# A fused transformer block on eight cores: another order of the attention units, masks bank by bank, and the second tile's copies in the wait for the root

## The chip, the cores and the metric

The kernel runs on all 8 cores of one Trainium2 chip, with no exchange between them. The time is the device time of the slowest core, in microseconds (us). A core has five engines, each with its own in-order queue: TensorE (PE: matrix products into the eight banks of PSUM), VectorE (DVE), ScalarE (ACT), GpSimd (POOL) and SyncE (SP, which only issues DMA here). They meet by semaphores.

## The reference

One transformer block over x of 2048 rows and 128 columns, without a batch:

```
x = x + layernorm(attention(layernorm(x)))
x = x + layernorm(ffn(layernorm(x)))

attention: 16 heads of 8 columns, q, k, v with bias, rotary turning of q and k,
           scores * 1/sqrt(8), causal mask, softmax, weighted sum of v, Wo and bias
ffn:       h = silu(x w1 s) * (x w2 s); h = gelu(h h1 s); h = gelu(h h2 s); h w3 s
           (ternary weights, 128 -> 512 -> 512 -> 512 -> 128)
```

## The kernel before

Each core computes 256 of the 2048 rows, every eighth one, as two tiles of 128 (the first tile holds the early rows, the second the late ones). Keys and values of all rows are computed on every core. So there are three stages.

**Prologue**, to about 35 us of the span: norm, projections and rotary turning of all keys, values and own queries.

**Attention**, to about 99 us. It runs in eight *units*. A unit (g, j) is a group g of four heads and one tile j of queries. A unit of the first tile (j = 0) sees half of the keys and is called short here, one of the second (j = 1) sees all and is called long. Each unit has four steps:

- *Maxima.* TensorE multiplies queries and keys into one PSUM bank at a time (a *score block*, line 626; a block on the diagonal gets a mask product first, line 599), and VectorE takes the block's row maximum (line 1173). A short unit has 6 blocks, a long one 14. Blocks come in pairs, one for each half of TensorE's rows. A ring of three banks holds them: a block waits until VectorE has released the one three places ahead.
- *Negation.* When the last maximum is in, TensorE turns the maxima (line 631) and VectorE subtracts them (line 1184) inside the packed queries, so that scores come out shifted.
- *Scores.* For each *slot* (a pair of key tiles; 4 in a short unit, 8 in a long one) TensorE makes transposed scores (line 675), ScalarE their exponential (line 910), and GpSimd cuts the diagonal (line 1022). Four slots of a unit are cut; their widths fall from 8 query blocks to 2.
- *Weighted sums.* TensorE adds up weights times values over the unit's slots (line 699), ScalarE copies the sum (line 901), TensorE turns it (line 636), VectorE normalises it (lines 1192 and 1194).

When all four units of a tile are through, the *end chain* of that tile follows: turn (640), output projection (657 for the bias, 645), then on VectorE its statistics (1124, 1126, 1128), a root on GpSimd (1028), the residual sum with its own statistics (1147 on; called the tile's first sum here), a second root, the normed rows (1161), their turning on TensorE (648) and two copies, a high and a low part (1210, 1212), that feed the next stage. Idle TensorE is given warm-up matmuls (line 594) in this time.

**Feed-forward**, from about 107 us: four layers of products on both tiles together, then the last norm and the output.

All queues between prologue and feed-forward are written out by `schedule()`, a planner in plain Python that runs when the kernel is built. It keeps a rough clock for each engine and picks what TensorE does next by an urgency with twelve weights `W`; the orders of the other engines follow from that. `ORDER` lists the units. `SIDE_BY_SIDE_FROM` is the first unit whose two diagonal masks are issued next to each other, with the two products behind them; in units before that, mask and product of one block stand together, bank by bank. `fill(n, s)` issues n warm-up matmuls. Among the end chain's entries `proj` is the projection with its statistics, `ln1` the first sum, `ln2` the normed rows and `turn` the turning with its copies.

Of the kernel before, what the change touches and what calls it, by code (L numbers as in the profile page):

```python
# [44 lines left out]
MRING = 3  # L45
# [10 lines left out]
KEYS_PACKED = PACK["one_rows"].stop  # L56


ORDER = [(0, 0), (0, 1), (1, 1), (2, 1), (3, 1), (1, 0), (2, 0), (3, 0)]
KEYS_LOAD = [CH, T // OWN, T, T]  # L60
FIRST_UNITS = 1

# [1 line left out]
def key_slots(j):  # L64

    return HBLOCKS * (j + 1) // KPS
# [10 lines left out]
def on_diagonal(j, kp):  # L77
    return KPS * kp >= HBLOCKS * j
# [1 line left out]

FILL_GAP = 0.15
DELAY = 2
SIDE_BY_SIDE_FROM = 5
SLOTS = [(u, g, j, kp) for u, (g, j) in enumerate(ORDER) for kp in range(key_slots(j))]
LAST_SLOT = [max(s for s, e in enumerate(SLOTS) if e[0] == u) for u in range(len(ORDER))]
CUTS = [s for s, (u, g, j, kp) in enumerate(SLOTS) if on_diagonal(j, kp)]
# [5 lines left out]
def pieces(u):  # L92

    g, j = ORDER[u]
    return [("max", u, t, c, p) for t in range(HMT * j, HMT * (j + 1)) for c in range(t + 1) for p in range(PAIRS_G)]
# [5 lines left out]
def norm_before(j):  # L101

    return max(u for u, o in enumerate(ORDER) if o[1] == j)

# [1 line left out]
VECTOR_ONLY = ("ln1", "ln2")  # L106


W = (0.405, 0, 4.317, 12.364, 0.087, 4.996, 10.85, 0, 3, 0.161, 0.109, 0.088)


def schedule():

    enter = {"column": 0.2, "row": 0.095, "full": 0.095}
    hop = 0.19
# [3 lines left out]
    t = {"pe": 0.0, "dve": 0.0, "act": 0.0, "pool": 0.0}  # L119
    pe, dve, act, pool = [], [], [], []  # L120
    maxima = list(pieces(0)) + [("neg", 0)]
    for u in range(1, len(ORDER)):
        behind = DELAY if u > 1 else 0
        maxima += pieces(u)[:behind] + ([("neg", u - 1)] if u > 1 else []) + pieces(u)[behind:]
    maxima.append(("neg", len(ORDER) - 1))
    turns = []
    free, banks = [0.0] * MRING, [0.0] * SRING
    exp_end, pv_end, max_end, neg_row = {}, {}, {}, {}
    st = pv = mx_at = ring = copied = rstds = halves = 0
    o_free, mode, last_max = 0.0, "row", None  # L130
# [13 lines left out]
    def moments(end):  # L144
        nonlocal rstds
        fill(end)
        t["pool"] = max(t["pool"], end + hop) + 0.6
        pool.append(("rstd", rstds))
        rstds += 1
        return t["pool"] + hop  # L150

    def follow(e, end):
        kind, x = e[0], e[1]
        if kind == "norm" and x in (norm_before(1), norm_before(0)):
            turns.append((end + hop, ("aturn", ORDER[x][1])))
        elif kind == "aturn":
            turns.append((end + hop, ("proj", x)))
        elif kind in ("proj", "ln1"):
            later.append((moments(end), ("ln1" if kind == "proj" else "ln2", x)))
        elif kind == "ln2":  # L160
            turns.append((end + hop, ("turn", x)))

    def level(e):
        if e[0] == "norm":
            last = any(f[1] == ("norm", norm_before(0)) for f in turns)
            return 1 if ORDER[e[1]][1] == 1 else 0 if last else 2
        return 0 if e[1] == 0 or e[0] == "turn" else 1

    while mx_at < len(FIRST):
        e = maxima[mx_at]  # L170
# [7 lines left out]
    free = [t["dve"]] * MRING  # L178
    later = []
    while pv < len(SLOTS) or turns or later:  # L180
        while later and later[0][0] <= t["dve"]:
            e = later.pop(0)[1]
            t["dve"] += 0.4 if e[0] == "ln2" else 1.3
            dve.append(e)
            follow(e, t["dve"])
        found = []
        held = ("proj", 0) in dve and ("ln2", 0) not in dve
        if turns and not held:
# [2 lines left out]
        if mx_at < len(maxima):  # L191
            e = maxima[mx_at]
            if e[0] == "max" and e[2] == e[3] and e[4] == 0 and e[1] >= SIDE_BY_SIDE_FROM:
                found.append((max(free[ring % MRING], free[(ring + 1) % MRING]), "max"))
# [13 lines left out]
                found.append((ready, "pv"))  # L208
        if not found:
            t["dve"] = max(t["dve"], later[0][0])  # L210
            count = int((t["dve"] - t["pe"]) / 0.215)
            if count > 0:
                pe.append(("fill", count, st))
                t["pe"] += 0.215 * count
            continue

        def form(kind):
            return ("column" if kind == "pv" else
                    "row" if kind == "st" or (kind == "max" and maxima[mx_at][0] == "max") else "full")

        def urgency(f):

            beside = f[1] == "max" and maxima[mx_at][0] == "max" and last_max is not None
            start = max(f[0], last_max if beside else t["pe"])
            waits = {"turn": (0.0, W[11], W[0])[level(turns[0][1])] if turns else 0.0, "max": W[1] if t["dve"] < start + W[2] else W[3],
                     "st": W[4] if t["act"] < start + W[5] else W[6], "pv": W[7] if st - pv >= W[8] else W[9]}
            return start + waits[f[1]] + W[10] * (form(f[1]) != mode)

        ready, kind = min(found, key=urgency)
        gap = max(ready, t["pe"]) - t["pe"]  # L230
        if gap >= FILL_GAP and t["pe"] >= banks[st % SRING] and not (kind == "max" and last_max is not None):
            pe.append(("fill", max(1, int((gap - 0.1) / 0.215)), st))
            t["pe"] += 0.215 * pe[-1][1]
            mode = "full"
        wanted = form(kind)
        if mode != wanted:
            t["pe"] += enter[wanted]
        mode = wanted
        if kind == "max" and maxima[mx_at][0] == "max":
            e = maxima[mx_at]  # L240
            mx_at += 1
            start = max(ready, t["pe"] if last_max is None else last_max)
            if e[2] == e[3] and (e[1] < SIDE_BY_SIDE_FROM or e[4] == 0):
                start += column * CH
# [11 lines left out]
        if kind in ("turn", "max"):  # L256
            e = turns.pop(0)[1] if kind == "turn" else maxima[mx_at]
# [43 lines left out]


PE_ORDER, DVE_ORDER, ACT_ORDER, POOL_ORDER = schedule()
RING_INDEX = {}
_at = 0
# [11 lines left out]
def block_kernel(nc, x_in, own_in, pack_in, wo_in, cos_in, sin_in, maskb_in, bo_in, s3_in,  # L317
# [5 lines left out]
    with ctx:  # L323
# [203 lines left out]
        def _(pe):  # L527
# [68 lines left out]
            def masked(n, p):  # L596

                rows = slice(HALF * p, HALF * (p + 1))
                nc.tensor.matmul(ring_tile(n), maskb[rows, 0:P], maskb[rows, P:], start=True, stop=False)  # L599

            def ring_entry(e):
# [4 lines left out]
                if kind == "max":  # L606
# [10 lines left out]
                    if c == t:  # L617
                        pe.wait_ge(mask_loaded, 16)
                        if u < SIDE_BY_SIDE_FROM:
                            masked(n, p)  # L620
# [745 lines left out]
```

## Time and profile before

| | |
|---|---|
| median of 3 runs | 129.70 us (129.62 to 129.72) |
| the profiled execution | 129.55 us |
| its span on the slowest core | 127.8 us (the eight cores: 126.5 to 127.8) |
| busy, share of the span | PE 94%, DVE 70%, ACT 54%, POOL 50% |
| chain that ended last, by engine | PE 82%, DVE 7%, ACT 4%, issue 3% |
| row maxima on VectorE | 80, 50.2 us busy |
| warm-up matmuls | 75 weight loads, 70 of them recorded as products, 20.3 us busy |

A share is an average over stages that have different limits; TensorE's matmuls overlap, and its warm-ups count as busy. The span runs from the first to the last instruction of the slowest core; 1.75 us of the execution's time lie around it.

### The profile page before, as it was taken

The page shows a single profiled execution, that of the slowest core. Times are in us where ns is not written, and L with a number is a line of the kernel's source. Part 1 is how long each engine was busy: PE and PEld are TensorE (multiplying, and loading weights), DVE is VectorE, ACT ScalarE, POOL GpSimd, SP SyncE. Part 2 cuts the span into 40 slices and gives each one's busy share as a digit, 9 for nine tenths or more (in the row PEclk, how much of TensorE's full clock was granted, in tenths as well). Part 3 has the DMA queues.
Part 4 walks back from the last instruction along what each step waited for, and adds up shares of the span by engine and source line. Part 5 has one row for each costly group of instructions (what it writes and reads, how often), then busy time and mean ns, then how long its engine had stood idle before and what let it go on. Part 6 is the DMA issues. An engine that isn't in the chain of part 4 may idle for free.

```text
span 127.8 us, 3658 instructions; the slowest of 8 cores (126.5 to 127.8 us)
## 1 busy us (share of the span) xinstructions
PE 119.6 (94%) x1410; PEld 84.0 (66%) x1415; DVE 89.6 (70%) x225; ACT 68.7 (54%) x122; POOL 64.2 (50%) x116
## 2 busy tenths in 40 slices
PE   5999999999899999999999999999999998999970
PEld 2344477366666455777777785788786545999960
DVE  0166799689888998999889897869726654813142
ACT  1263368963873009839826855958565401849130
POOL 8548715503309999679559949346247130000011
PEclk9999999999999999999999999999999999999997
DMA  2899997243426899735340000000000000000001
GB/s 72 144 264 130 260 227 233 41 87 82 92 112 163 131 187 154 111 92 103 87 135 14 5 0 5 3 5 0 5 5 0 0 0 5 0 0 0 0 5 41
DMA packets 5490, 9.59 MB, mean 75 GB/s; under 512 B 865, under 2 KB 2402, under 8 KB 5282
## 3 DMA queue, kind: packets, MB, share of 16 engines
q1 hardware_dynamic: 5474, 9.36, 33.8%
q8 instruction: 12, 0.20, 0.7%
q14 instruction: 4, 0.03, 0.1%
HBM read 6.86 MB, written 0.13 MB: 55 GB/s over the span
## 4 chain that ended last, share of the span: by engine, by line
PE 82%; DVE 7%; ACT 4%; issue 3%; POOL 1%; POOLq 1%; DVEq 0%; ACTq 0%
PE PS L594 14%; PE PS L699 14%; PE PS L626 12%; PE PS L675 10%; PE PS L783 9%; PE PS L546 6%; PE PS L599 4%; ACT PR L910 4%; PE PS L775 3%; DVE mpart L1173 2%; PE PS L631 2%; PE PS L587 2%; PE PS L575 2%; PE PS L537 1%; DVE K L1120 1%
## 5 line engine op out<-in xcount | busy, mean ns | idle before, releaser
L1173 DVE TENSOR_REDUCE mpart<-PS 128x1 f32<-128x512 f32 x80 | 50.2, 684 | 5.1 <-PE PS L626 4.9
L910 ACT ACTIVATE PR<-PS 128x1024 f32<-128x1024 f32 (+3 forms) x48 | 36.7, 811 | 20.0 <-PE PS L675 19.5
L626 PE MATMUL PS<-KP,QB 64*128 64x512 f32 x80 | 30.5, 522 | 0.2
L1022 POOL TENSOR_SCALAR_AFFINE_SELECT PR<-PR 128x64 f32<-128x64 f32 x64 | 14.7, 258 | 19.2 <-ACT PR L910 19.0
L594 PE MATMUL PS<-warm 128*128 128x512 bf16 x70 | 20.3, 426 | 1.5 <-POOL warm L946 1.4
L699 PE MATMUL PS<-PR,values 128*32 128x128 f32 (+7 forms) x768 | 21.4, 246 | 0.2
L675 PE MATMUL PS<-QB,KP 64*128 64x256 f32 (+3 forms) x192 | 20.4, 281 | 0.6 <-ACT PR L910 0.5
L675 PEld LDWEIGHTS PS<-QB,KP 64*128 64x128 f32 x192 | 17.3, 185 | 4.0 <-ACT PR L910 2.4
L699 PEld LDWEIGHTS PS<-PR,values 128*32 128x32 f32 x768 | 15.9, 110 | 5.4 <-issue 3.2
L1028 POOL TENSOR_TENSOR rstd<-var,nhalf 128x1 f32<-128x1 f32 x6 | 3.4, 570 | 24.2 <-DVE var L1128 24.2
L594 PEld LDWEIGHTS PS<-warm 128*128 128x128 bf16 x75 | 7.8, 108 | 10.8 <-issue 4.6
L626 PEld LDWEIGHTS PS<-KP,QB 64*128 64x128 f32 x80 | 11.6, 189 | 4.8 <-DVE mpart L1173 1.8
L1013 POOL TENSOR_SCALAR h_high<-h 128x512 fp32r<-128x512 f32 x8 | 11.9, 1489 | 0.0
L961 POOL TENSOR_TENSOR Klow<-K,Khigh 128x512 fp32r<-128x512 f32 x4 | 5.1, 1274 | 11.9 <-ACT Khigh L833 11.9
L1009 POOL TENSOR_TENSOR h_low<-h,h_high 128x512 fp32r<-128x512 f32 x8 | 10.2, 1278 | 0.5
L599 PE MATMUL PS<-maskb 64*128 64x512 bf16 x32 | 9.0, 386 | 0.4 <-DVE mpart L1173 0.3
L1052 DVE BATCH_NORM_STATS2 stats<-X 128x6 f32<-128x128 f32 x16 | 3.5, 279 | 6.8 <-DMA X<-in_x 6.8
L546 PE MATMUL PS<-XT,pack 128*128 128x512 f32 x16 | 7.8, 611 | 0.3 <-ACT XT L818 0.3
L845 ACT ACTIVATE XN<-X,nmr,rstd 128x128 f32<-128x128 f32 x12 | 5.1, 484 | 3.0 <-DVE nmr L1066 2.9
L966 POOL MEMSET KP<- 128x2048 f32 x3 | 5.4, 1803 | 1.4 <-DVE XN L1069 1.4
L924 ACT ACTIVATE silu<-PS,pack 128x256 f32<-128x256 f32 x4 | 1.9, 475 | 7.5 <-PE PS L775 7.5
L956 POOL TENSOR_TENSOR rstd<-var,nhalf 128x4 f32<-128x4 f32 x4 | 4.0, 1012 | 3.2 <-DVE var L1059 3.0
(119 smaller groups left out, 175.4 us busy)
## 6 DMA issues: line engine op xcount, KB each, us to landing
h<-in_h SPq DMA_DIRECT2D x8, 256.0 KB, 2.8
X<-in_x SPq DMA_DIRECT2D x4, 256.0 KB, 7.9
cos<-in_cos SPq DMA_DIRECT2D x4, 256.0 KB, 9.2
sin<-in_sin SPq DMA_DIRECT2D x4, 256.0 KB, 8.1
KP<-Khigh SPq DMA_DIRECT2D x8, 128.0 KB, 4.2
w<-in_w SPq DMA_DIRECT2D x1, 512.0 KB, 7.6
KP<-Khigh SPq DMA_DIRECT2D x8, 64.0 KB, 2.4
KP<-Klow SPq DMA_DIRECT2D x4, 128.0 KB, 4.4
```

What stands on the lines that cost most here:

```text
L546: last = nc.tensor.matmul(PS[:, bank_of(k) + a, :], const("wk")[:, a * C:(a + 1) * C], XT[:, cols_of(k)], start=True, stop=True)
L594: nc.tensor.matmul(PS[:, bank, :], warm[:, 0:P], warm[:, :], start=True, stop=True)
L599: nc.tensor.matmul(ring_tile(n), maskb[rows, 0:P], maskb[rows, P:], start=True, stop=False)
L626: last = nc.tensor.matmul(tile, queries, KP[rows, g, c * CH:(c + 1) * CH], start=(c < t), stop=True)
L675: last = nc.tensor.matmul(PS[:, SBANK + PAIRS_G * (s % SRING) + p, at:at + blocks * PAIR_COLS], KP[rows, g, kt * P:(kt + 1) * P], QB[rows, ...
L699: last = nc.tensor.matmul(PS[SLOT * h:SLOT * (h + 1), OB, q0:P], values[:, first:first + SLOT], weights, start=(kt == 0), stop=(kt == HBLO ...
L783: return nc.tensor.matmul(PS[:, bank + m, 0:ROWS], weights[w][:, k, m * P:(m + 1) * P], inputs[x][:, k, :], start=(k == 0 and n == 0), sto ...
L910: nc.scalar.activation(PR[:, s % PRING, :, :, :].rearrange("p m (k b) c -> p (m k) (b c)", k=KPS)[:, :, 0:width], PS[:, bank:bank + PAIRS_ ...
L1009: nc.gpsimd.tensor_tensor(parts[1][:, k, :], whole_w[:, k, :], parts[0][:, k, :], ALU.subtract).then_inc(w_split, 1)
L1013: nc.gpsimd.tensor_scalar(parts[0][:, k, :], whole_w[:, k, :], 1.0, None, ALU.mult).then_inc(w_high, 1)
L1022: nc.gpsimd.affine_select(out=edge, in_=edge, pattern=[[0, PAIRS_G], [0, PAIR], [CORES, STEP]], base=CORES - 1, channel_multiplier=-1, com ...
L1173: nc.vector.tensor_reduce(dst, tile, AX.X, ALU.max).then_inc(ring_used, 1)
```

## The change

Only constants and `schedule()` change. The eight units are reordered: short units first and second and two short ones last, instead of one first and three last. Masks are issued bank by bank in every unit. The planner's weights are others. In the end chain the planner may put the second tile's turning and copies right behind the first tile's first sum, ahead of its normed rows; it subtracts 0.6 from the warm-ups that precede such a wait; and behind the last weighted slot it counts warm-ups more sparingly.

```diff
-ORDER = [(0, 0), (0, 1), (1, 1), (2, 1), (3, 1), (1, 0), (2, 0), (3, 0)]
+ORDER = [(0, 0), (1, 0), (0, 1), (1, 1), (2, 1), (3, 1), (2, 0), (3, 0)]
...
-SIDE_BY_SIDE_FROM = 5
+SIDE_BY_SIDE_FROM = 8
...
-W = (0.405, 0, 4.317, 12.364, 0.087, 4.996, 10.85, 0, 3, 0.161, 0.109, 0.088)
+W = (0.219, 0, 5.54, 15.235, 0.077, 5.533, 7.07, 0, 3, 0.173, 0.101, 0.094)
...
             follow(e, t["dve"])
+            waiting = [f for f in turns if f[1] == ("turn", 1)]
+            if e == ("ln1", 0) and waiting:
+                turns.remove(waiting[0])
+                pe.append(("turn", 1))
+                dve.append(("turn", 1))
+                t["dve"] += 0.6
+                free[ring % MRING] = t["dve"] + hop
+                ring += 1
...
-            count = int((t["dve"] - t["pe"]) / 0.215)
+            count = int((t["dve"] - t["pe"] - 0.6) / 0.215)
...
-            pe.append(("fill", max(1, int((gap - 0.1) / 0.215)), st))
-            t["pe"] += 0.215 * pe[-1][1]
-            mode = "full"
+            count = max(1, int((gap - 0.1) / 0.215)) if pv < len(SLOTS) else (
+                0 if pe[-1][0] == "fill" else int((gap - 0.45) / 0.215))
+            if count:
+                pe.append(("fill", count, st))
+                t["pe"] += 0.215 * count
+                mode = "full"
```

What this makes of the queues is seen in three places. Eleven lines are added to the file ahead of the kernel's body, so line 626 of before is 637 of the changed one, and so on.

The first is TensorE around the second unit's negation (`identr,mx`), a long unit before; `warm` are warm-ups, `KP,QB` score blocks, `maskb` masks. Before:

```order
L594 MATMUL PS<-warm 128x512
L599 MATMUL PS<-maskb 128x512
L626 MATMUL PS<-KP,QB 128x512
L599 MATMUL PS<-maskb 128x512
L626 MATMUL PS<-KP,QB 128x512
L594 MATMUL PS<-warm 128x512
L626 MATMUL PS<-KP,QB 128x512 x2
L594 MATMUL PS<-warm 128x512 x2
L631 MATMUL PS<-identr,mx 128x128 x2
L594 MATMUL PS<-warm 128x512
```

The same place of the changed kernel, where the second unit is a short one (`PR,values` are weighted sums, `QB,KP` scores):

```order
L637 MATMUL PS<-KP,QB 128x512
L710 MATMUL PS<-PR,values 32x128 x4
L710 MATMUL PS<-PR,values 32x112 x4
L710 MATMUL PS<-PR,values 32x96 x4
L710 MATMUL PS<-PR,values 32x80 x4
L637 MATMUL PS<-KP,QB 128x512
L642 MATMUL PS<-identr,mx 128x128 x2
L637 MATMUL PS<-KP,QB 128x512
L710 MATMUL PS<-PR,values 32x64 x4
L710 MATMUL PS<-PR,values 32x48 x4
```

The negation has moved ahead, among the first unit's weighted sums, and no warm-ups stand around it.

The second place is TensorE between the last two negations of the changed kernel, which are those of two short units; the weighted sums are those of the last long unit:

```order
L642 MATMUL PS<-identr,mx 128x128 x2
L710 MATMUL PS<-PR,values 32x128 x16
L637 MATMUL PS<-KP,QB 128x512 x2
L610 MATMUL PS<-maskb 128x512
L637 MATMUL PS<-KP,QB 128x512
L686 MATMUL PS<-QB,KP 128x256 x4
L686 MATMUL PS<-QB,KP 128x192 x4
L710 MATMUL PS<-PR,values 32x128 x16
L610 MATMUL PS<-maskb 128x512
L637 MATMUL PS<-KP,QB 128x512
L686 MATMUL PS<-QB,KP 128x128 x4
L647 MATMUL PS<-pack,OT 128x128
```

Behind the last row come two more weighted slots of the long unit and the last negation, so that nine slots of scores and ten of weighted sums are left by then; before, five and eight were. Before, both masks of a pair stood together there.

The third place is VectorE in the end chain, from the first tile's turned sum (`aT`) on. Before:

```order
L1199 TENSOR_SCALAR aT<-PS,pack 128x128
L1161 TENSOR_SCALAR yn<-Xown,mv,rstd 128x128
L1135 TENSOR_SCALAR x<-Xown,shift 128x128
L1124 BN_STATS stats<-PS 128x6
L1126 BN_AGGR mv<-stats 128x2
L1128 TENSOR_SCALAR var<-mv 128x1
L1147 SCALAR_TENSOR_TENSOR Xown<-PS,rstd,Xown 128x128
...
L1161 TENSOR_SCALAR yn<-Xown,mv,rstd 128x128
L1210 CAST XT_high<-PS 128x128
L1212 TENSOR_TENSOR XT_low<-PS,XT_high 128x128
```

And in the changed kernel (`yb` marks the second tile):

```order
L1210 TENSOR_SCALAR aT<-PS,pack 128x128
L1158 SCALAR_TENSOR_TENSOR Xown<-yb,rstd,Xown 128x128
L1161 TENSOR_TENSOR shift<-mv,rstd 128x1
L1135 BN_STATS stats<-Xown 128x6
L1137 BN_AGGR mv<-stats 128x2
L1139 TENSOR_SCALAR var<-mv 128x1
L1135 BN_STATS stats<-PS 128x6
...
L1221 CAST XT_high<-PS 128x128
L1223 TENSOR_TENSOR XT_low<-PS,XT_high 128x128
L1172 TENSOR_SCALAR yn<-Xown,mv,rstd 128x128
L1221 CAST XT_high<-PS 128x128
```

The second tile's first sum has moved from a place ahead of the last normalisation to one behind the turned sum, its normed rows from there to behind the first tile's statistics, and its copies from behind the first tile's normed rows to ahead of them.

## Rows read from the trace of the kernel before

**Rows 1.** Windows: length, busy time (and instructions) of each engine, PEclk, DMA share, GB/s.

```profile
45.57:75.62 30.05, 29.86 (x483) 21.93 (x482) 27.80 (x51) 18.91 (x25) 23.93 (x35) 1.00 0.45 90
75.62:92.42 16.80, 16.27 (x352) 12.60 (x352) 13.59 (x30) 11.81 (x18) 9.01 (x25) 1.00 0.01 3
```

**Rows 2.** VectorE's groups, 36.16 to 92.9: busy, mean ns | idle before, releaser.

```profile
L1173 DVE TENSOR_REDUCE mpart<-PS 128x1 f32<-128x512 f32 x74 | 46.4, 684 | 5.1 <-PE PS L626 4.9
L1184 DVE SCALAR_TENSOR_TENSOR QB<-PS,QB 128x256 fp32r<-128x256 f32 x8 | 3.3, 419 | 1.6 <-PE PS L631 1.6
L1177 DVE TENSOR_REDUCE mx<-mpart 128x4 fp32r<-128x16 f32 (+1 forms) x7 | 1.2, 168 | 0.2
L1194 DVE TENSOR_TENSOR AT<-PS,rec 128x32 f32<-128x32 f32 x4 | 0.8, 192 | 0.1
L1192 DVE RECIPROCAL rec<-PS 128x4 f32<-128x4 f32 x4 | 0.7, 175 | 0.0
```

**Rows 3.** VectorE's timeline in the first long unit: start, length, instruction, [idle before].

```profile
40.80 4.28 DVE L1173 TENSOR_REDUCE mpart<-PS 128x1 f32<-128x512 f32 x7 [0.36 <-PE PS L626]
```

**Rows 4.** The chain of waits, its marks: start, length, what.

```profile
45.57 0.27 PE PS L631 x2
...
75.62 0.37 PE PS L631 x2
...
92.42 0.37 PE PS L631 x2
...
99.13 0.25 PE PS L699 x15
```

**Rows 5.** The chain of waits, pieces that price TensorE's work.

```profile
52.86 0.33 PE PS L599 x2
53.18 0.23 PE PS L626
...
82.16 1.01 PE PS L699 x32
83.17 0.43 PE PS L626 x2
...
84.98 0.32 PE PS L599 x2
...
85.53 0.46 PE PS L675 x8
...
93.26 0.85 PE PS L699 x32
...
94.75 0.45 PE PS L699 x31
...
96.55 0.26 PE PS L636
...
98.81 0.32 PE PS L594
```

**Rows 6.** VectorE's timeline in the end chain.

```profile
98.62 0.34 DVE L1147 SCALAR_TENSOR_TENSOR Xown<-yb,rstd,Xown 128x128 f32<-128x128 f32 x1
...
99.68 0.15 DVE L1128 TENSOR_SCALAR var<-mv 128x1 f32<-128x1 f32 x1
...
101.38 0.34 DVE L1161 TENSOR_SCALAR yn<-Xown,mv,rstd 128x128 f32<-128x128 f32 x1
...
102.11 0.30 DVE L1124 BATCH_NORM_STATS2 stats<-PS 128x6 f32<-128x128 f32 x1 [0.20 <-PE PS L645]
...
105.36 0.35 DVE L1161 TENSOR_SCALAR yn<-Xown,mv,rstd 128x128 f32<-128x128 f32 x1 [0.66 <-POOL rstd L1028]
106.32 0.29 DVE L1210 CAST XT_high<-PS 128x128 fp32r<-128x128 f32 x1 [0.61 <-PE PS L648]
...
106.85 0.28 DVE L1210 CAST XT_high<-PS 128x128 fp32r<-128x128 f32 x1
```

**Rows 7.** TensorE's timeline, the first turning of the normed rows.

```profile
106.01 0.27 PE L648 MATMUL PS<-pack,yn 128*128 128x128 f32 x1
```

## The prediction

> **What bounds the kernel now.** I read the windows first, cut at TensorE's four negations that part the middle of the kernel, then VectorE's groups, then the chain of waits, and last the timelines of the end chain. The windows [rows 1] show one engine each as the pacer. In the long middle, 30.05 us, VectorE is busy for 27.80 us: it takes the row maximum of one score block after another. In the next 16.80 us it has 13.59 us of work and TensorE 16.27: TensorE leads there, with the scores and weighted sums that the long units left behind. VectorE's groups give the size of the stream [rows 2]: 74 maxima, 46.4 us, with 5.1 us of idle time in front of them, nearly all until a TensorE score product. Seven maxima run in 4.28 us, so 0.61 each in a row [rows 3]. A short unit has 6 of them, a long one 14.
>
> The marks in the chain [rows 4] are the negations at 45.57 (end of the first long unit), 75.62 (end of the last long one) and 92.42 (last of all), and the last weighted slot at 99.13. So from the last long unit's negation to the last weighted slot there are 23.51 us, for three short units.
>
> **The change part by part.** The eight units are the same, in another order, and every engine does the same maxima, scores and sums. What differs is which stage the second short unit stands in: it goes from the back, where TensorE leads, to the front, where VectorE leads and TensorE fills its idle time with warm-up matmuls.
>
> *Front.* Up to the first long unit's negation VectorE now has 20 maxima instead of 14. Added are 6 x 0.61 = 3.67, one final reduction 0.17 and one negation 0.42 [rows 2, 3]: 4.26 us. TensorE's added slots are short and lie beside that. VectorE idled 0.36 us once in this stretch [rows 3]; with twice the slots in TensorE's queue I add 0.3, the nearest row, for the moment at which two weighted slots stand ahead of a score block. Front: +4.55. From below it is 4.26; from above, with the idle share of the long middle (2.25 of 30.05 us [rows 1], 7.5% of some 14.5 us), it is 5.3.
>
> *Three long units after it.* The same pattern as before, 30.05 us. One thing is new at its end: two weighted slots of the last but one long unit (0.85 [rows 5]) now stand ahead of the last negation, of which VectorE's queue covers the most. I take +0.25, between 0 and 0.6. A gain isn't excluded either: one normalisation fewer stands in VectorE's queue by then, 0.18 + 0.19 us [rows 2], so -0.3 at the lowest.
>
> *Back, two short units instead of three.* I count the new order from the last long unit's negation in three steps.
> First to the next negation: VectorE has 6 maxima, 3.67, a final reduction, a negation and a normalisation, 0.17 + 0.42 + 0.37, together 4.63; TensorE's share (two lone weighted slots, one pair of blocks, four scores, three masked blocks and a masked pair) is shorter, so VectorE sets it.
> Second to the last negation, TensorE's queue by the pieces of [rows 5]: negation 0.37, two full weighted slots 1.01, a pair of blocks 0.43, a lone masked block 0.50, two scores 0.46, two full weighted slots 1.01, a lone masked block 0.50, a score 0.23 (half of 0.46), a normalisation's transposition 0.26, two weighted slots 0.85: 5.62 us. VectorE needs under 4 there, so TensorE sets it.
> Third from the last negation to the last weighted slot: 6.71 us before (92.42 to 99.13 [rows 4]). Four scores more, 2 x 0.46, two small weighted slots 0.45, one transposition 0.26, and one warm-up of 0.32 less [rows 5]: 8.02, and 0.1 for scores that now wait for ScalarE's exponentials: 8.1.
> Sum 18.35 against 23.51: -5.15. A lone masked block has no row among these: a pair takes 0.33 + 0.23 = 0.56, so one is worth between 0.28 and 0.56; 0.50 is near the pair, since mask and product of one block follow each other. With TensorE's pieces 10% lighter or heavier the sum is 17.0 to 19.7.
>
> *Masks bank by bank.* Two masks laid side by side took 0.32 us (84.98) and two of a unit that was already bank by bank took 0.33 (52.86) [rows 5]. Where both blocks of a pair stand together the edit costs nothing; what costs is that more blocks stand alone, which the sums above hold. The row on which this matters is the pair behind a weighted slot, 0.43 for two (83.17), against 0.23 for one product behind its own mask (53.18): entering the row form costs about 0.2. The Trainium skill has this as a rule that speaks against the change: changing the tiling mode drains the array (TensorEngine Tiling, Key Properties). By that rule each pair that is parted pays the entry twice; with three parted pairs in the back that would be 0.6 us more than if it did not hold, and the trace agrees with it by those 0.2 us.
>
> *End chain.* From the last weighted slot the order on VectorE decides. The second tile's first sum (five instructions, from 98.62 to the end of the row at 99.68, 1.21 us [rows 6]) lay in the wait for the last weighted slot; now it stands between the first tile's turned sum and its statistics. These started at 102.11; with 1.21 us of work from 101.38 on, where VectorE is through with the turned sum, they start no earlier than 102.55 (the five rows overlap their neighbours by a little): +0.45. The second tile's normed rows (101.38, two instructions) slip into the wait for the root, which is over 0.6 us long: nothing. The second tile's two copies (106.32 to 106.85, 0.53 us) move ahead of the last normed rows (105.36), into the idle 0.66 us there. The last transposition is also no longer behind warm-ups: VectorE was done at 105.71, TensorE turned at 106.01 [rows 7] and the copies began 0.31 later. So the last copy, at 106.85 before, can start at 105.75 + 0.31 = 106.06: -0.8. Together -0.35. If the copies don't fit the wait it is +0.2; if the second tile's sum finds a gap further ahead it is -0.8.
>
> GpSimd now masks the last two slots ahead of the first root and not behind it; that took part of the wait in the 6.71 us, and I count nothing.
>
> *Sum.* 4.55 + 0.25 - 5.15 - 0.35 = -0.7 us. The profiled execution took 129.55 us for a span of 127.8; 128.85 is the forecast against it. The median of the runs shown is 129.70, 0.15 above that execution, so 128.9 to 129.0 as a median; I take 128.9.
>
> **The rivals.**
> *The back does not give back what the front costs (slower).* Place: TensorE between the last long unit's negation and the last weighted slot. For it speaks that TensorE is busy 16.27 of 16.80 us there [rows 1]: taking out a short unit takes out only its TensorE work, by [rows 5] a negation 0.37, scores 0.92, weighted slots 0.85 + 0.45, and blocks 0.56 + 0.43 + 0.56, together 4.15, while the front adds up to 5.3. Five masked blocks stand alone there now, at 0.28 more than half a pair each. It decides when the front idles for over 0.6 us and the lone blocks cost their full 0.56: 4.86 + 0.25 - 4.15 - 0.35 is +0.6, so 130.3 us as a median; the lone blocks' 1.4 us I set there against the waits and the warm-up that go from the back in any case. Against it: VectorE's 3.2 us of idle in that stretch [rows 1] say that TensorE's order there also had bubbles which a shorter back loses.
> *Nothing to be seen.* The second tile's sum lands on the path in full and the end chain gives 0; the front idles at the middle's share: +5.0 + 0.25 - 5.15: 129.7 us. For it speaks that the same instructions run on the same engines.
> *All of the back's idle goes.* The front at 4.26, the middle at 0, the back at 17.5 (bubbles gone in its first step, TensorE at its pieces), the end at -0.6: -2.3, so 127.4 us as a median. For it: the 3.2 us. Against: TensorE's queue is in order and the short slots still wait for ScalarE.
> *A clock that falls* with fewer warm-ups in the end chain: the granted clock was 1.00 in every window of [rows 1]; I give it no case of its own, it would add to the first rival.
>
> **How the numbers follow.** The forecast's own case, 128.3 to 129.4, has 0.44; all idle gone, 127.0 to 128.3, 0.20; nothing to be seen, within 0.2% (0.26 us, about what a measurement of this kernel can tell), 0.18; slower 0.18. The range leaves out half of the case below 128 and the far half of the slower one: 127.9 to 130.1. Faster 0.64, same 0.18, slower 0.18.
>
> **What would show it.** In the new trace: the first long unit's negation on TensorE at about 50.1 us (45.57 + 4.55); from there 30.3 us to the last long one's, at 80.4; the last weighted slot near 98.8; and the last copy ahead of the feed-forward about 7.4 us behind it (7.72 before [rows 4, 6]). VectorE's idle time in front of maxima should fall from 5.1 to about 4 us. Wrong would be: the first long unit's negation past 51 us with idle time until score blocks; more than 19 us in the back; the second tile's copies behind the last normed rows' wait; or the statistics of the first tile later than 3.9 us behind the last weighted slot (2.98 before).

## The result: slower by 1.2 %, and where the time went

The changed kernel took 131.16 us as a median (130.32 to 131.52, four runs), the kernel before 129.66 us beside it: a ratio of 1.0116, with a 95% interval of 1.0091 to 1.0141. It is slower, by 1.5 us, where 128.9 us was forecast; the range ended at 130.1. The profiled execution took 130.95 us. Two executions of 139.6 and 139.8 us, one of the kernel before and one of an experiment, in which the cores of one die had a mean clock of 0.83 to 0.95, are another state and are left out of every median and count below.

From the page of the changed kernel: the span, TensorE's busy share in 40 slices of the span, the clock granted to it in the same slices (tenths), the chain's shares, and the groups of the maxima and of the warm-ups.

```profile
span 129.1 us, 3641 instructions; the slowest of 8 cores (127.0 to 129.1 us)
...
PE   5999999999899999999999999999998798999970
...
PEclk9999999999999999999999999999999869999999
...
PE 82%; ACT 7%; DVE 4%; issue 4%; POOL 1%; POOLq 1%; ACTq 0%; DVEq 0%
...
L1184 DVE TENSOR_REDUCE mpart<-PS 128x1 f32<-128x512 f32 x80 | 50.3, 684 | 4.4 <-PE PS L637 4.0
...
L605 PE MATMUL PS<-warm 128*128 128x512 bf16 x62 | 19.1, 461 | 1.4 <-POOL warm L957 1.4
```

The line to stop at is PEclk. It stands at its highest digit for 31 slices, falls to 8 and 6 tenths in the next two, which lie in the end chain, and comes back. PE's own row dips there too, to 8 in the slice ahead of the fall and to 7 in its first. The page is that of one core, the slowest; so the next view is that of all cores: span and mean granted clock.

```profile
core 0: 129.1 us, clock 0.987
...
core 2: 127.8 us, clock 1.000
core 3: 129.1 us, clock 0.987
...
core 5: 128.9 us, clock 0.987
```

Three cores, 0, 3 and 5, are a microsecond or more longer than the other five (127.0 to 127.9 us), and they have the lowest clock. They lie on both dies. In the four executions 15 of 32 cores show such a clock (under 0.99), three to five in each, and the slowest core was always one of them. Of the kernel before no core did, in the executions that stood beside these runs and the experiments.

So the result has two parts, and they are best told apart by TensorE's marks of the prediction: the negations, the last weighted slot, the first product of the feed-forward. I measure from mark to mark, since the cores enter the attention at different times (the first negation is at 34.3 us on one and 35.3 on another). Between two marks the eight cores of a profiled execution lie within 0.05 us of each other, the last step of fallen cores apart:

| step, us | before | after | difference | forecast |
|---|---|---|---|---|
| first negation to the first long unit's | 10.06 | 14.35 | +4.29 | +4.55 |
| three long units | 30.11 | 30.90 | +0.79 | +0.25 |
| from there to the last weighted slot | 23.51 | 18.90 | -4.61 | -5.15 |
| last weighted slot to feed-forward, full clock | 8.13 | 7.89 | -0.24 | -0.35 |
| the same on a core whose clock fell | - | 9.41 | +1.28 | none |
| all, full clock | 71.82 | 72.05 | +0.2 | -0.7 |

At full clock the change is worth nothing: +0.2 us. On a core whose clock falls the last step is 1.52 us longer again (9.41 - 7.89), and the slowest core is one of those. The sum on such a core, 1.75 us, is a little over the 1.5 of the medians, since the core that falls needn't be the one that entered the attention last.

The fall itself, in the windows: length, busy time and number of instructions of PE, PEld, DVE, ACT and POOL, PEclk, DMA share, GB/s. First core 3 of the changed kernel, from its last weighted sums to the fall, and then in two stretches of its end chain:

```profile
98.88:102.30 3.42, 2.39 (x42) 1.52 (x42) 2.58 (x13) 1.56 (x2) 0.58 (x1) 1.00 0.00 0
...
99.60:103.00 3.40, 2.57 (x11) 1.36 (x12) 2.56 (x14) 1.47 (x2) 0.85 (x2) 0.90 0.00 0
103.00:106.40 3.40, 3.40 (x12) 1.42 (x11) 2.28 (x11) 0.00 (x0) 1.40 (x3) 0.60 0.00 0
```

Core 2 of the changed kernel, which keeps its clock, in the stretch that starts with the same weighted sums:

```profile
99.03:102.45 3.42, 2.38 (x42) 1.52 (x42) 2.57 (x13) 1.56 (x2) 0.58 (x1) 1.00 0.00 0
```

And the kernel before, in a stretch that lies in the same way to its last weighted slot:

```profile
98.84:102.26 3.42, 3.42 (x31) 1.73 (x31) 2.15 (x11) 1.56 (x2) 0.56 (x1) 1.00 0.00 0
```

TensorE was busy all the 3.42 us before and for 2.4 of them after. A PEclk of 0.60 over a stretch mixes full speed, 2.4 GHz, with the lower level of 1.2 GHz. Up to the fall core 2 and core 3 have the same instructions and the same work (2.38 and 2.39 us; the 2.57 of core 3's second line holds warm-ups that the fall had already made longer). One keeps its clock and the other loses it: with this work either happens, and which core it takes I can't say.

TensorE's timeline on core 3 (start, length, instruction, count, [idle before]) shows what the idle time is made of, and what the fall costs:

```profile
99.93 0.30 PE L647 MATMUL PS<-pack,OT 128*128 128x128 f32 x1 [0.54 <-ACT OT L912]
...
100.83 0.30 PE L651 MATMUL PS<-pack,AT 128*128 128x128 f32 x1 [0.38 <-DVE AT L1205]
...
101.96 3.71 PE L605 MATMUL PS<-warm 128*128 128x512 bf16 x9
105.45 0.40 PE L659 MATMUL PS<-pack,yn 128*128 128x128 f32 x1
105.67 2.35 PE L605 MATMUL PS<-warm 128*128 128x512 bf16 x10
107.85 0.27 PE L659 MATMUL PS<-pack,yn 128*128 128x128 f32 x1
```

And on core 2, where the clock stayed up:

```profile
102.11 2.11 PE L605 MATMUL PS<-warm 128*128 128x512 bf16 x9
104.05 0.27 PE L659 MATMUL PS<-pack,yn 128*128 128x128 f32 x1
104.16 2.32 PE L605 MATMUL PS<-warm 128*128 128x512 bf16 x10
106.47 0.30 PE L659 MATMUL PS<-pack,yn 128*128 128x128 f32 x1
```

Before the fall there are short waits only, the longest 0.54 us: for ScalarE's copy of the last weighted sum, for VectorE's normalisation and, between bias and projection, for VectorE's turned sum. The kernel before filled them with 2, 3 and 1 warm-ups; the changed planner leaves 0, 1 and 0. Then a warm-up, 0.23 us in a row on core 2, takes 0.41 on core 3. Their number is fixed when the kernel is built, so nine of them hold TensorE for 3.71 us and not 2.11, and the second tile's turning behind them starts at 105.45, 1.40 us later than on core 2 (1.55 later counted from the last weighted slot, which is 0.15 earlier on core 3). VectorE's timelines show where that goes. Core 3:

```profile
105.89 0.29 DVE L1221 CAST XT_high<-PS 128x128 fp32r<-128x128 f32 x1 [0.74 <-PE PS L659]
...
106.43 0.34 DVE L1172 TENSOR_SCALAR yn<-Xown,mv,rstd 128x128 f32<-128x128 f32 x1
...
108.16 0.29 DVE L1221 CAST XT_high<-PS 128x128 fp32r<-128x128 f32 x1 [1.40 <-PE PS L659]
```

Core 2:

```profile
102.71 0.29 DVE L1135 BATCH_NORM_STATS2 stats<-PS 128x6 f32<-128x128 f32 x1
...
105.22 0.28 DVE L1221 CAST XT_high<-PS 128x128 fp32r<-128x128 f32 x1
...
105.97 0.35 DVE L1172 TENSOR_SCALAR yn<-Xown,mv,rstd 128x128 f32<-128x128 f32 x1
...
106.80 0.29 DVE L1221 CAST XT_high<-PS 128x128 fp32r<-128x128 f32 x1 [0.48 <-PE PS L659]
```

On core 2 the second tile's copies (105.22) lie ahead of the last normed rows, in the wait for the root, where the change put them. On core 3 they come at 105.89 and the normed rows wait for them. Ten more warm-ups stand between the two turnings, and VectorE waits 1.40 us for the last one: the copy is at 108.16, not 106.80.

### The profile page after: what moved, and what is told of

It reads as the page before. It is cut to its first block, busy times and chain, and to the rows that moved or that the text cites. A ratio compares the mean times of both kernels' runs of the same rounds, so it can differ in the third digit from the quotient of the medians.

```text
span 129.1 us, 3641 instructions; the slowest of 8 cores (127.0 to 129.1 us)
## 1 busy us (share of the span) xinstructions
PE 120.1 (93%) x1402; PEld 84.9 (66%) x1406; DVE 88.8 (69%) x225; ACT 67.8 (52%) x122; POOL 64.4 (50%) x116
## 4 chain that ended last, share of the span: by engine, by line
PE 82%; ACT 7%; DVE 4%; issue 4%; POOL 1%; POOLq 1%; ACTq 0%; DVEq 0%
PE PS L710 14%; PE PS L605 14%; PE PS L637 12%; PE PS L686 9%; PE PS L794 9%; PE PS L557 6%; ACT PR L921 5%; PE PS L610 4%; PE PS L786 2%; PE PS L642 2%; PE PS L598 2%; PE PS L586 2%; PE PS L548 1%; PE PS L567 1%; DVE mpart L1184 1%
## 5 line engine op out<-in xcount | busy, mean ns | idle before, releaser
L637 PE MATMUL PS<-KP,QB 64*128 64x512 f32 x80 | 32.6, 520 | 0.4 <-issue 0.3
L686 PE MATMUL PS<-QB,KP 64*128 64x256 f32 (+3 forms) x192 | 23.0, 284 | 0.7 <-ACT PR L921 0.6
L686 PEld LDWEIGHTS PS<-QB,KP 64*128 64x128 f32 x192 | 18.9, 185 | 3.8 <-ACT PR L921 2.6
L605 PE MATMUL PS<-warm 128*128 128x512 bf16 x62 | 19.1, 461 | 1.4 <-POOL warm L957 1.4
L637 PEld LDWEIGHTS PS<-KP,QB 64*128 64x128 f32 x80 | 12.8, 189 | 4.6 <-DVE mpart L1184 1.3
L605 PEld LDWEIGHTS PS<-warm 128*128 128x128 bf16 x66 | 7.3, 114 | 11.0 <-issue 6.1
L610 PE MATMUL PS<-maskb 64*128 64x512 bf16 x32 | 10.6, 387 | 0.1
L829 ACT ACTIVATE XT<-PS 128x512 f32<-128x512 f32 x4 | 2.4, 598 | 5.6 <-PE PS L548 5.6
```

The source lines that it names most:

```text
L605: nc.tensor.matmul(PS[:, bank, :], warm[:, 0:P], warm[:, :], start=True, stop=True)
L637: last = nc.tensor.matmul(tile, queries, KP[rows, g, c * CH:(c + 1) * CH], start=(c < t), stop=True)
L686: last = nc.tensor.matmul(PS[:, SBANK + PAIRS_G * (s % SRING) + p, at:at + blocks * PAIR_COLS], KP[rows, g, kt * P:(kt + 1) * P], QB[rows, ...
```

## Experiments

My theory (A): the thinner warm-ups in three waits in a row let the clock fall on some cores, and that is the loss; at full clock the change is worth about nothing. Its rival (B): the order costs the time, and the clock would fall or not whatever the warm-ups. Behind these stood the question why the order gave no 0.7 us. "Last step" below is from the last weighted slot to the first product of the feed-forward.

**The changed kernel with the warm-ups of before in the three waits.**

```diff
-norm7, fill 1, aturn0, bias0
+fill 2, norm7, fill 3, aturn0, bias0, fill 1
```

> The changed kernel with the warm-ups of the kernel before put back at three places of the end chain (two ahead of the last turned sum, three instead of one behind it, one between bias and projection of the first tile); all else is as in the changed kernel. Theory A, the clock: the sparser warm-ups let the granted clock fall to 0.5 in the end chain on some cores, which costs those cores 1.3 us; with the warm-ups back no core falls there, all spans lie within 127.0 to 127.9 us, the time is 129.4 to 129.9 us. Rival B, the queues: the order itself makes the end chain late (the second tile's first sum behind the turned sum, late projection), the fall only goes along with it: the time stays at 130.9 to 131.4 us.

Measured: 129.86 us against 129.52 as medians; the ratio over all executions is 1.0040 (1.0016 to 1.0064). The clock fell on 3 of 96 cores over twelve executions, where the expectation was none; two of these executions took 130.97 and 131.13 us. No kept trace shows where it fell there. On the cores of the profiled execution, which kept their clock, the steps are those of the changed kernel at full clock, 7.89 us the last, 72.05 in all. So by the medians 1.2 of the 1.5 us hang on five warm-ups. What stays is 0.3 us by the medians and 0.2 to 0.8 by the ratio; the +0.2 between the marks is part of it, and the three falls may be another.

**The kernel before with exactly those warm-ups thinned.**

```diff
-fill 2, norm7, fill 3, aturn0, bias0, fill 1
+norm7, fill 1, aturn0, bias0
```

> The kernel before with only these warm-ups thinned as in the changed kernel: none ahead of the last turned sum, one instead of three behind it, none between bias and projection. Order of the units, masks and all queues else are those of before. Theory A: the clock falls on some cores, those are 1.2 to 1.6 us longer, the time is 130.5 to 131.3 us. Rival B: the clock stays or falls without a cost in time, 129.5 to 129.9 us.

Measured: 130.97 us, ratio 1.0109 (1.0081 to 1.0137): nearly the whole loss, in the old order. The clock fell on 18 of 48 cores; their last step is 9.82 us, the others' 8.13, and every other step is as before. Windows of core 0, in the columns of the windows above, and TensorE's timeline:

```profile
97.80:101.20 3.40, 2.39 (x28) 1.33 (x27) 2.12 (x11) 1.56 (x2) 0.56 (x1) 1.00 0.00 0
101.20:104.60 3.40, 3.40 (x10) 1.17 (x9) 1.83 (x9) 0.00 (x0) 1.10 (x2) 0.50 0.00 0
```

```profile
100.92 5.95 PE L597 MATMUL PS<-warm 128*128 128x512 bf16 x19
```

Here a whole stretch is at 0.50, the lower level, right behind one in which TensorE was busy for 2.39 of 3.40 us. Nineteen warm-ups in a row take 5.95 us; of the kernel before, 18 recorded ones took 4.26. B falls: the new order isn't needed for the fall or its cost.

**One of the three waits alone.** In the kernel before, first without the two warm-ups ahead of the last normalisation, then with one behind it for three.

```diff
-fill 2, norm7
+norm7
```

> The kernel before with only the two warm-ups taken out that stand in the wait for the last sum's copy. If any such thinning lets the clock fall: some executions over 130.3 us. If only several waits in a row do it: 129.3 to 129.8 us in all executions.

```diff
-norm7, fill 3
+norm7, fill 1
```

> The kernel before with only two of the three warm-ups taken out that stand between the last turned sum and the first tile's turning. If any such thinning lets the clock fall: some executions over 130.3 us. If only several waits in a row do it: 129.3 to 129.8 us in all executions.

Measured: ratios 0.9988 (0.9968 to 1.0008) and 1.0000 (0.9973 to 1.0027), the same time, though three executions of the second took 129.9 to 130.1 us. The clock fell on none of 80 cores in either, and the last steps are unchanged. Neither of these two waits left bare does anything by itself; together with the third they let the clock fall. The third alone, and two of the three, were not run, and whether the number of waits decides or how much work is left out in all (two warm-ups here, five there) isn't shown.

**The end chain's part by itself.** In the kernel before, the second tile is turned and copied ahead of the first tile's normed rows, with one run of warm-ups parted in two.

```diff
-PE:  fill 8, fill 11, turn1, fill 1, turn0
+PE:  fill 8, turn1, fill 9, turn0
-DVE: ln1:0, ln2:0, turn1, turn0
+DVE: ln1:0, turn1, ln2:0, turn0
```

> The kernel before with one part of the change: the second tile's turning and its two copies stand ahead of the first tile's normed rows, in the wait for the root, and the 20 warm-ups around the turnings become 8 ahead of the first and 9 between the two. If the copies were on the path (0.53 us) and the last turning late behind warm-ups (0.3 us): 128.8 to 129.2 us. If another wait takes their place (the root, or the weights' halves): 129.5 to 129.8 us.

Measured: 128.78 us, ratio 0.9944 (0.9926 to 0.9962): faster than both kernels. The last step is 7.47 us for 8.13, and the clock fell on none of 48 cores. TensorE's timeline on its slowest core:

```profile
103.63 0.27 PE L653 MATMUL PS<-pack,yn 128*128 128x128 f32 x1
103.74 2.10 PE L599 MATMUL PS<-warm 128*128 128x512 bf16 x9
105.85 0.30 PE L653 MATMUL PS<-pack,yn 128*128 128x128 f32 x1
```

And VectorE's:

```profile
104.61 0.28 DVE L1215 CAST XT_high<-PS 128x128 fp32r<-128x128 f32 x1
...
105.36 0.35 DVE L1166 TENSOR_SCALAR yn<-Xown,mv,rstd 128x128 f32<-128x128 f32 x1
...
106.19 0.29 DVE L1215 CAST XT_high<-PS 128x128 fp32r<-128x128 f32 x1 [0.48 <-PE PS L653]
```

The normed rows are at 105.36 as before [rows 6]; the first turning is at 103.63 where it was at 106.01 [rows 7], and the last copies start at 106.19 instead of 106.85. This is the -0.8 of the prediction's end chain, in the size of 0.66.

**Is it the place of the copies?** The refilled changed kernel, with VectorE's order put back.

```diff
-DVE: turn1, ln2:0, turn0
+DVE: ln2:0, turn1, turn0
```

> As the first of these runs (changed kernel, warm-ups back), but the second tile's copies stand on VectorE behind the first tile's normed rows again, as before the change. If the copies in the wait are worth what the working said: 0.4 to 0.6 us above the first run, 129.9 to 130.4 us. If the last turning on TensorE decides in any case: the same as the first run within 0.15 us.

Measured: 129.80 us as a median of eleven, ratio 1.0026 (1.0008 to 1.0044), no more than the refilled kernel's 129.86; the last step is 7.90 against 7.89. The expectation of a loss missed. VectorE's timeline on core 4, and TensorE's last turning:

```profile
106.07 0.35 DVE L1178 TENSOR_SCALAR yn<-Xown,mv,rstd 128x128 f32<-128x128 f32 x1 [0.66 <-POOL rstd L1045]
106.33 0.28 DVE L1227 CAST XT_high<-PS 128x128 fp32r<-128x128 f32 x1
106.65 0.29 DVE L1229 TENSOR_TENSOR XT_low<-PS,XT_high 128x128 fp32r<-128x128 f32 x1
106.90 0.29 DVE L1227 CAST XT_high<-PS 128x128 fp32r<-128x128 f32 x1
```

```profile
106.56 0.30 PE L665 MATMUL PS<-pack,yn 128*128 128x128 f32 x1
```

The copies have two waits to lie in: that for the root, and that for the last turning, which has to be made (106.56) while they run (106.33 to 106.90). In the kernel before they could use neither, because the second tile's turning stood behind nineteen warm-ups. The gain is the early turning on TensorE; where VectorE copies it is worth nothing.

**The order by itself**, with the weights and rules of before.

```diff
-ORDER = [(0, 0), (0, 1), (1, 1), (2, 1), (3, 1), (1, 0), (2, 0), (3, 0)]
+ORDER = [(0, 0), (1, 0), (0, 1), (1, 1), (2, 1), (3, 1), (2, 0), (3, 0)]
```

> The kernel before with one part of the change: the order of the units, with the weights, the masks and the end chain's rules of before; the planner lays out everything anew. If moving the second short unit to the front costs what it gives back (measured with the whole change: +4.29 and +0.79 us ahead, -4.61 behind): 129.8 to 130.4 us, with the sum from the first negation to the last weighted slot near 64.1 us (63.7 before). If the order alone would gain and the other weights lose it: under 129.3 us.

Measured: 131.30 us, ratio 1.0120 (1.0078 to 1.0161), above the expectation, and with no clock fall on any of 32 cores. From the first negation to the last weighted slot it takes 63.86 us (63.69 before, 64.15 in the changed kernel); the loss is in the last step, 9.86 us. TensorE's timeline in it:

```profile
99.32 0.44 PE L636 MATMUL PS<-pack,OT 128*128 128x128 f32 x2
99.60 0.38 PE L594 MATMUL PS<-warm 128*128 128x512 bf16 x1
...
100.55 2.11 PE L594 MATMUL PS<-warm 128*128 128x512 bf16 x9
...
103.68 4.26 PE L594 MATMUL PS<-warm 128*128 128x512 bf16 x19
```

And VectorE's:

```profile
100.87 0.34 DVE L1147 SCALAR_TENSOR_TENSOR Xown<-yb,rstd,Xown 128x128 f32<-128x128 f32 x1
...
102.00 0.17 DVE L1192 RECIPROCAL rec<-PS 128x4 f32<-128x4 f32 x1
```

With the old weights the planner left normalisations of earlier units behind the last weighted slot (the turned sums at 99.32). On VectorE three of them and the second tile's first sum (from 100.87) stand ahead of the last normalisation, which starts at 102.00; the nine warm-ups fill TensorE's wait for it. The first tile's statistics come 4.78 us behind the last weighted slot, where they came after 3.05 before, and that is the whole loss. So the order by itself did cost time, without any fall, and the new weights are part of what it needs. For the forecast the other number matters: up to the last weighted slot the order gives nothing under either set of weights, 0.2 us longer with the old and 0.5 with the new.

**Masks bank by bank**, in both directions: in the refilled changed kernel they are laid side by side again, in the kernel before they are parted.

```diff
-SIDE_BY_SIDE_FROM = 8
+SIDE_BY_SIDE_FROM = 5
```

> The changed kernel with the warm-ups back and the masks side by side again from the sixth unit on; the planner lays out the last three units anew from that. If bank by bank costs what lone masked blocks were feared to cost (up to 0.28 us each): 129.2 to 129.6 us. If it costs nothing: 129.7 to 130.1 us. If the new layout loses more than the masks give (it puts warm-ups around two negations): over 130.1 us.

```diff
-SIDE_BY_SIDE_FROM = 5
+SIDE_BY_SIDE_FROM = 8
```

> The kernel before with one part of the change: masks bank by bank in all units; the planner parts two more pairs of blocks by that. If masks bank by bank cost nothing where blocks stay together and little where they part: 129.3 to 129.8 us. If each parted pair costs 0.3 to 0.5 us more: 130.0 to 130.6 us.

Measured: side by side in the new order 129.77 us, ratio 1.0021 (0.9994 to 1.0047), 72.17 us from mark to mark against 72.05. Parted in the old order 129.98 us, ratio 1.0029 (1.0007 to 1.0052), 72.23 us against 71.82, between its two expectations. The planner laid out other things anew in both. In the new order the last long unit took 10.97 us for 10.54, and the back 18.59 for 18.90. In the old one the last negation came 0.76 us sooner behind the one before (4.05 for 4.81), and the last weighted slot 1.29 later behind that (8.00 for 6.71). So neither run tells the price of a mask from that of its new layout. What a lone block costs can be read from the kernel before: on TensorE's timeline a masked pair takes 0.46 us up to the next piece (84.91 to 85.37), and a masked block by itself 0.54 (62.68 to 63.22).

**How much of the third step of the back is ScalarE?** The refilled changed kernel with the exponentials of slots 39 to 47 at half their width. This leaves out half of those weights, so the output is another one; every instruction stays.

```diff
-                width = PAIR_COLS * blocks_of(j, kp)
+                width = PAIR_COLS * blocks_of(j, kp) // (2 if s >= 39 else 1)
```

> The changed kernel with the warm-ups back, and ScalarE makes only the first half of each exponential's columns in the last nine slots (39 to 47): half of their width is left out of the computation. In the changed kernel on cores with a full clock, the last negation to the last weighted slot took TensorE 8.9 us, where the working had 8.1. If the difference is waiting for ScalarE's exponentials: 8.0 to 8.4 us here. If TensorE's own pieces are dearer than their rows (entering and leaving the row form more often): 8.7 to 8.9 us.

Measured, in one execution: from the last negation to the last weighted slot 8.4 to 8.5 us on its cores, where the changed kernel takes 8.91. So 0.45 to 0.5 us of that step hang on ScalarE. TensorE's timeline of the changed kernel on core 2 shows the waits themselves, behind the last negation at 90.33:

```profile
90.70 0.73 PE L686 MATMUL PS<-QB,KP 64*128 64x64 f32 x8
...
92.71 0.44 PE L686 MATMUL PS<-QB,KP 64*128 64x128 f32 x4
93.31 0.41 PE L686 MATMUL PS<-QB,KP 64*128 64x64 f32 x4 [0.16 <-ACT PR L921]
...
96.19 0.44 PE L686 MATMUL PS<-QB,KP 64*128 64x128 f32 x4 [0.27 <-ACT PR L921]
```

Twice the scores wait for an exponential, 0.43 us together: they need their bank back, and the bank comes back when ScalarE has read it. The rows show a second thing. Two slots of scores that run together take 0.65 us up to the next piece (90.70 to 91.35), one by itself 0.34 to 0.44. All nine take 3.19 us in this step, and the five of the kernel before took 1.69. Part of that hangs on the waits too: with halved exponentials the two slots at 92.71 and 93.31 run together and take 0.57 us for 0.78, and a new wait of 0.23 for VectorE appears later in the step. The result lies between expectation and rival: more than nothing, less than the whole miss of 0.8.

**A version that beats both kernels.** The kernel with the early turning (128.78 us), with GpSimd's last two cuts ahead of the first tile's root, as the changed kernel has it, and without the warm-ups at the last two weighted slots.

```diff
-POOL: rstd0, cut46, cut47
+POOL: cut46, cut47, rstd0
-PE:   fill 1, pv46, fill 1, pv47
+PE:   pv46, pv47
```

> The kernel before with the second tile's turning early (as in the third run, 128.78 us), and GpSimd masks the last two slots ahead of the first root, with no warm-ups around the last two weighted slots. If the last weighted slots waited for GpSimd: they come 0.4 us earlier, of which the second tile's first sum, which then waits for its root, takes back 0.2: 128.5 to 128.7 us. If that sum takes back all: 128.8 to 129.0 us. If the clock falls on a core by the warm-ups that are gone: over 129.5 us.

Measured: 128.60 us (128.44 to 129.04, twelve executions), ratio 0.9929 (0.9908 to 0.9950), and the clock fell on none of 96 cores. From the last negation the last weighted slot comes after 6.05 us and not 6.71; 0.35 of that is given back in the last step (7.82 against 7.47): the root now ends behind the cuts, the second tile's first sum waits for it, and the last normalisation stands behind that sum on VectorE. The interval overlaps that of the early turning alone, so the times don't show that the rest is a further gain; the marks do (70.87 us in all for 71.17).

## Why the prediction was wrong, point by point

**The clock.** The step that failed reads: "A clock that falls with fewer warm-ups in the end chain: the granted clock was 1.00 in every window of [rows 1]; I give it no case of its own". Those windows end at 92.42 us, and they show TensorE as the kernel before kept it, busy with the very warm-ups that the change takes out. They say nothing of a stretch in which TensorE idles for 1.0 of 3.42 us. The case was worth 1.5 us on a core that it strikes, and it struck three to five of eight cores in each execution, of which the slowest counts. The runs show it from both sides: thinned in the old order, nearly the same loss; refilled in the new one, falls on 3 of 96 cores and 1.2 of the 1.5 us back. The Trainium skill (TensorE: Matmul & The Clock Gate, A second HAM failure mode) tells of a kernel whose TensorE idles briefly but often between groups of matmuls and whose clock goes down and up for it; the trace here agrees in that the clock fell behind brief waits, 0.54 us the longest, and shows one fall per core and not many. None of the four signs of being wrong that the prediction names came on a core that kept its clock, and none of them looked at the clock.

**Front, +4.55.** Right in kind, 0.26 too high: +4.29, the six maxima, the reduction and the negation of 4.26 with nothing on top. VectorE's idle time in front of maxima is 4.4 us, from 5.1 [rows 2]; about 4 was forecast.

**Three long units, +0.25.** Mis-sized: +0.79. By the marks all of it is in the last one (10.54 us for 9.67, with +0.06 and -0.14 in the other two). The prediction let VectorE's queue cover most of the two weighted slots that now stand ahead of the last long negation, 0.85 us. The size fits their whole price, but no run took them away alone, and VectorE's own windows part it otherwise: over the three units it works for 28.22 us where it was 27.87, and idles for 2.70 where it was 2.25. The cause stays open.

**The back, -5.15.** Its first two steps came as worked out, 4.44 us for 4.63 and 5.55 for 5.62. The third is the term that was mis-sized: 8.91 for 8.1. Two of its pieces were too small. "Four scores more, 2 x 0.46" is 1.5 us by the timelines (3.19 for 1.69), since the slots mostly stand alone there. "0.1 for scores that now wait for ScalarE's exponentials" is 0.43 of idle time, and 0.45 to 0.5 by the run with halved exponentials, which takes back a little of the first piece as well. Smaller pieces came out some 0.1 below the working.

**Masks.** The lone blocks came as priced where the working used them: in the back's second step a lone masked block with two scores took 0.98 us (0.96 in the working) and one with a single score 0.71 (0.73). Whether pairs bank by bank cost nothing no run shows by itself.

**End chain, -0.35.** -0.24 at full clock. The +0.45 for the second tile's first sum came nearly as forecast, +0.41: the first tile's statistics start 3.46 us behind the last weighted slot, from 3.05 by the same mark (the 2.98 of the prediction counts from a row that starts 0.07 later). The gain of 0.8 came as 0.65. The prediction gave it two reasons, the copies in the wait for the root and the last turning out from behind warm-ups; the second, with the second tile's turning made early, is the cause, and where the copies lie is worth nothing. Without the second tile's sum on the path the gain is 0.66.

**GpSimd's two cuts, "I count nothing".** Together with two warm-ups they are worth 0.66 us ahead of the last weighted slot in the old order, and half of that (0.3) in the end; which of the two gives it was not parted.

With the terms as measured the sum is 4.29 + 0.79 - 4.61 - 0.24 = +0.2: without the fall the time would have been "nothing to be seen", the second rival, for other reasons, and still 0.9 us off the forecast's -0.7. (That rival takes 5.0 for a front that idles at the middle's share, where the working itself has 5.3; with 5.3 its sum is +0.4.) The first rival named the back, which gave 4.61, between that rival's 4.15 and the forecast's 5.15; its 130.3 us have the sign of the result, not its cause.

## What to carry to other kernels

Warm-ups in short waits are not idle work: look at the waits of TensorE that follow each other, and at the granted clock of every core, before one of them is thinned, and count a clock that falls on some cores as a loss on all, since the slowest core is the time. Warm-ups counted in matmuls ahead of work that matters carry the harm on, since they slow down with the clock (nine took 3.71 us for 2.11 here); let the work go ahead of them where it is ready. And try the parts of a change alone: one of them, the early turning, was worth 0.7 us in the old order and was lost among the others.

## What the runs showed of the hardware

- The granted clock fell from 2.4 to 1.2 GHz without any long wait of TensorE: the longest were 0.54 and 0.38 us. It fell on 15 of 32 cores in the changed kernel and on 18 of 48 in the old order thinned likewise, on none of 160 with one wait thinned (two of the three were tried), and still on 3 of 96 in the changed kernel with the warm-ups back.
- Cores with the same instructions and the same waits differ in it: core 2 kept its clock with 2.38 us of work in 3.42, core 3 lost it with 2.39. Why is open.
- At full clock the steps of the changed kernel and of the kernel before repeat within 0.05 us over all eight cores, so differences of 0.1 us can be read from one profile, which the times of whole runs can't give.
